# Residual adds moved into PSUM, LayerNorms that read PSUM, and a one-pass masked maximum, on eight cores

## The edit

1. Before the first LayerNorm, PE multiplies X by the identity into `C[b]`, and the transposes of z become products with the identity that accumulate onto it. The VectorE add is gone; the statistics and the normalisation read PSUM.
2. Before the second LayerNorm, the transposes of `yT[b]` open the PSUM group and the products with `GT` accumulate onto them. Here also the VectorE add is gone and statistics and normalisation read PSUM.
3. The masked scores and the negated maximum come from one `tensor_tensor_reduce` for each half (128 x 256), with a scale of -1 and a minimum; the exponential has `scale=-1.0`.
4. The order of the own batches is written out per engine in `ORDER_D` instead of being computed from `CHAIN`. It keeps the order, with the new step `x` first on PE and the new step `sig` on ACT, a sigmoid of one column, ahead of `a1`.
5. `u5` and `u6` are gone, and `zT`, `yT`, `x6aT`, `h0T`, `h1T` lie closer together.

```diff
--- before.py
+++ after.py
@@ -101,8 +101,24 @@
 
 
 
-CHAIN = ["z", "zt", "n5", "yt", "qk", "s", "v", "p", "pv", "wo", "g", "n6", "a0", "u0", "u1", "a1"]
-LAG, UNIT, SECOND, STAGGER = 0, 3, 1.4, 1.5
+ORDER_D = {
...
+    "ACT": [("z", 0), ("z", 1), ("z", 2), ("z", 3), ("yt", 0), ("yt", 1), ("yt", 2), ("yt", 3), ("qk", 0), ("qk", 1),
+        ("qk", 2), ("qk", 3), ("s", 0), ("s", 1), ("s", 2), ("s", 3), ("p", 0), ("p", 1), ("p", 2), ("p", 3),
+        ("a0", 0), ("a0", 1), ("a0", 2), ("a0", 3), ("u0", 0), ("u0", 1), ("u0", 2), ("u0", 3), ("sig", 0),
+        ("a1", 0), ("a1", 1), ("a1", 2), ("a1", 3)],
...
+UNIT, SECOND, STAGGER = 3, 1.4, 1.5
@@ -131,11 +147,17 @@
     return dict(zip(uses[1:], uses[:-1]))
 
 
-def by_clock(steps, units, halves):
-
-    at = [(k + LAG * b, 0, b, steps[name], (b,)) for b in range(OWN) for k, name in enumerate(CHAIN) if name in steps]
+def own_batches(engine, steps):
+
+    for name, b in ORDER_D[engine]:
+        steps[name](b)
+
+
+def by_clock(units, halves):
+
+    at = []
     for s in range(STREAMS):
-        start = len(CHAIN) + LAG * (SB * (s + 1) - 1) + STAGGER * s
+        start = STAGGER * s
         at += [(start + UNIT * u + SECOND * half, 1, s, f, (u, s)) for u in range(units) for half, f in halves]
     for _, _, _, step, which in sorted(at, key=lambda x: x[:3]):
         step(*which)
@@ -228,7 +250,7 @@
         rs = [sb(f"rs{k}", [P, J]) for k in range(NLN)]
         bnE, mvE, veE, rsE = ([sb(f"{n}{s}", [P, SB * J] + k) for s in range(STREAMS)] for n, k in
                               [("bnE", [6]), ("mvE", [2]), ("veE", []), ("rsE", [])])
-        scratch = sb("scratch", [P, 2 * B])
+        scratch = sb("scratch", [P, 2 * B + 1])
         bnH = sb("bnH", [P, HC, B // 2, 6])
         mvH, veH, rsH, scH, shH = (sb(n, [P, HC, k]) for n, k in
                                    [("mvH", 2), ("veH", 1), ("rsH", 1), ("scH", 1), ("shH", 1)])
@@ -298,8 +320,7 @@
 
         QK2, Sc, E2, PT2 = ([Hall[:, 1].rearrange("p (b k q) n -> p b k q n", b=OWN, k=4)[:, b, k, 0:2, :]
                              for b in range(OWN)] for k in range(4))
-        u5, u6, zT, yT, x6aT, h0T, h1T = ([Hall[:, 0, OWN + 7 * b + k, :] for b in range(OWN)] for k in range(7))
-        u5, u6 = ([m.rearrange("p (j d) -> p j d", j=J) for m in k] for k in (u5, u6))
+        zT, yT, x6aT, h0T, h1T = ([Hall[:, 0, OWN + 5 * b + k, :] for b in range(OWN)] for k in range(5))
         R2, x6, y, yb, U1, V2t = ([sb(f"{k}_{i}", [P, J, D]) for i in range(OWN)]
                                   for k in ["R2", "x6", "y", "yb", "U1", "V2t"])
         nmax2, rsum2, rinv2 = (sb(k, [P, OWN, J]) for k in ["nmax2", "rsum2", "rinv2"])
@@ -571,7 +592,7 @@
                 g.wait_ge(dc["x6"], b + 1)
                 g.tensor_copy(X[:, b, :, :], x6[b][:]).then_inc(gc["save"], 1)
 
-            by_clock({"zt": zt, "n5": n5, "g": gg, "n6": n6}, 0, [])
+            own_batches("POOL", {"zt": zt, "yt": n5, "g": gg, "n6": n6})
 
             for s in range(STREAMS):
                 g.wait_ge(e_["st"], s + 1)
@@ -715,7 +736,7 @@
             def s2(b):
                 a.wait_ge(dc["max"], b + 1)
                 for j in range(J):
-                    e = a.activation(E2[b][:, j, :], Sc[b][:, j, :], ACT.Exp, bias=nmax2[:, b, j:j + 1],
+                    e = a.activation(E2[b][:, j, :], Sc[b][:, j, :], ACT.Exp, scale=-1.0, bias=nmax2[:, b, j:j + 1],
                                      accum_out=rsum2[:, b, j:j + 1])
                 e.then_inc(ac["exp"], 1)
 
@@ -749,13 +770,17 @@
                 a.wait_ge(L_dve[s]["c"], u + 1)
                 a.activation(tc[s][:, 0:n_], ct[s][:, 0:n_], ACT.Tanh).then_inc(L_act[s]["tc"], 1)
 
-            by_clock({
-                "z": z, "qk": qk2, "s": s2, "u0": u0,
+            def sig(b):
+
+                a.activation(scratch[:, 2 * B:2 * B + 1], eps[:, 0:1], ACT.Sigmoid)
+
+            own_batches("ACT", {
+                "z": z, "qk": qk2, "s": s2, "u0": u0, "sig": sig,
                 "yt": evac("yt", lambda b: yT[b], lambda b: C[b][:, 0:N]),
                 "p": evac("p", lambda b: PT2[b], lambda b: C[b][:].rearrange("p (k n) -> p k n", k=J)),
                 "a0": evac("a0", lambda b: x6aT[b], lambda b: C[b][:, 0:N]),
-                "a1": evac("a1", lambda b: Hall[:, 0, b, :], lambda b: C[b][:, 0:N], ACT.Relu)},
-                NU, [(0, gates), (1, tanh_c)])
+                "a1": evac("a1", lambda b: Hall[:, 0, b, :], lambda b: C[b][:, 0:N], ACT.Relu)})
+            by_clock(NU, [(0, gates), (1, tanh_c)])
 
         @block.tensor
         def _(pt):
@@ -1002,10 +1027,16 @@
                 mm2(c, c % 2)
 
 
+            def x(b):
+
+                pt.wait_ge(pool["save"], OWN)
+                pt.matmul(two(C[b]), ident[:], X[:, b, :, :], start=True, stop=False, skip_group_check=True)
+
             def zt(b):
                 pt.wait_ge(ac["z"], b + 1)
                 for j in range(J):
-                    mm = pt.transpose(C[b][:, j * P:(j + 1) * P], zT[b][:, j * P:(j + 1) * P], ident[:])
+                    mm = pt.matmul(C[b][:, j * P:(j + 1) * P], zT[b][:, j * P:(j + 1) * P], ident[:], start=False,
+                                   stop=True, skip_group_check=True)
                 mm.then_inc(pc["zt"], 1)
 
             def yt(b):
@@ -1046,7 +1077,13 @@
 
             def gg(b):
                 pt.wait_ge(dc["R"], b + 1)
-                times(b, GT, R2[b]).then_inc(pc["g"], 1)
+                for j in range(J):
+                    rows_ = C[b][:, j * P:(j + 1) * P]
+                    pt.transpose(rows_, yT[b][:, j * P:(j + 1) * P], ident[:])
+                    for c in range(J):
+                        mm = pt.matmul(rows_, GT[:, c, j * P:(j + 1) * P], R2[b][:, c, :], start=False,
+                                       stop=(c == J - 1), skip_group_check=True)
+                mm.then_inc(pc["g"], 1)
 
             def a0(b):
                 pt.wait_ge(dc["x6"], b + 1)
@@ -1088,8 +1125,9 @@
                     for gi, gate in enumerate("ifgo"):
                         mm(gi, Whh, shaped(ht[s], p), False, True).then_inc(L_pe[s], 1)
 
-            by_clock({"zt": zt, "yt": yt, "qk": qk2, "v": v2, "s": s2, "p": p2, "pv": pv, "g": gg, "u0": u0, "a0": a0,
-                      "u1": u1_, "a1": a1}, NU, [(0, gates)])
+            own_batches("PE", {"x": x, "zt": zt, "yt": yt, "qk": qk2, "v": v2, "s": s2, "p": p2, "pv": pv, "g": gg,
+                               "u0": u0, "a0": a0, "u1": u1_, "a1": a1})
+            by_clock(NU, [(0, gates)])
 
             for s in range(STREAMS):
                 pt.wait_ge(L_dve[s]["h"], NU)
@@ -1392,11 +1430,10 @@
 
             def zt(b):
                 d.wait_ge(pc["zt"], b + 1)
-                link(d.tensor_tensor(u5[b], two(C[b]), X[:, b, :, :], ALU.add))
-                stats(4 + b, u5[b], dc["st5"])
+                stats(4 + b, two(C[b]), dc["st5"])
 
             def n5(b):
-                normalise(4 + b, y[b], u5[b], b, gc["rs5"], dc["y"])
+                normalise(4 + b, y[b], two(C[b]), b, gc["rs5"], dc["y"])
 
             def v2(b):
                 d.wait_ge(pc["v"], b + 1)
@@ -1404,8 +1441,10 @@
 
             def s2(b):
                 d.wait_ge(pc["s"], b + 1)
-                link(d.tensor_tensor(Sc[b], C[b][:].rearrange("p (j n) -> p j n", j=J), ScoreBias[:], ALU.add))
-                d.tensor_reduce(nmax2[:, b, :], Sc[b], AX_X, ALU.max, negate=True).then_inc(dc["max"], 1)
+                for j in range(J):
+                    e = d.tensor_tensor_reduce(Sc[b][:, j, :], C[b][:, j * N:(j + 1) * N], ScoreBias[:, j, :], -1.0,
+                                               LARGEST, ALU.add, ALU.min, nmax2[:, b, j:j + 1])
+                    chain(e) if j < J - 1 else e.then_inc(dc["max"], 1)
 
             def wo2(b):
                 d.wait_ge(ac["exp"], b + 1)
@@ -1419,11 +1458,10 @@
 
             def gg(b):
                 d.wait_ge(pc["g"], b + 1)
-                link(d.tensor_tensor(u6[b], two(C[b]), y[b][:], ALU.add))
-                stats(4 + OWN + b, u6[b], dc["st6"])
+                stats(4 + OWN + b, two(C[b]), dc["st6"])
 
             def n6(b):
-                normalise(4 + OWN + b, x6[b], u6[b], b, gc["rs6"], dc["x6"])
+                normalise(4 + OWN + b, x6[b], two(C[b]), b, gc["rs6"], dc["x6"])
 
             def u0(b):
                 d.wait_ge(pc["u0"], b + 1)
@@ -1457,8 +1495,8 @@
                 d.tensor_tensor(dst, shaped(Gt[s][:, 3, :], p), shaped(tc[s], p), ALU.mult)\
                  .then_inc(L_dve[s]["h"], 1)
 
-            by_clock({"zt": zt, "n5": n5, "v": v2, "s": s2, "wo": wo2, "g": gg, "n6": n6, "u0": u0, "u1": u1_},
-                     NU, [(0, cell), (1, hidden)])
+            own_batches("DVE", {"zt": zt, "n5": n5, "v": v2, "s": s2, "wo": wo2, "g": gg, "n6": n6, "u0": u0, "u1": u1_})
+            by_clock(NU, [(0, cell), (1, hidden)])
 
             for s in range(STREAMS):
                 d.wait_ge(e_["t"], s + 1)
```

## The computation

```python
def L1(features, A):                       # ends in a BatchNorm over all 32 x 256 rows
    h = relu(_batchnorm(agg @ W1.T + b1, g1, be1))
    return _batchnorm(h @ W2.T + b2, g2, be2)

def L2(x, mask, pc_mask):                  # both masks are adj
    Q, K, V = x @ Wq + bq, x @ Wk + bk, x @ Wv + bv
    scores = einsum('bnh,bmh->bnm', Q, K) * scale + pc_mask[None] * alpha
    scores = where(mask[None] == 0, -1e9, scores)
    refined = softmax(scores) @ V @ Wo + bo + x
    child_sum = einsum('nm,bmd->bnd', pc_mask, refined)
    return refined + gamma * (child_sum - refined) * is_parent[None, :, None]

def L3(x, adj):
    h = relu(einsum('ts,bsh->bth', adj, x @ Wg0 + bg0))
    h = relu(einsum('ts,bsh->bth', adj, h @ Wg1 + bg1))
    ...                                    # LSTMs over windows of 1, 2, 3 and 4 rows of h, one after another

x = _layernorm(x + L0(x, adj))
x = _layernorm(x + L1(x, adj))             # first LayerNorm touched
x = _layernorm(x + L2(x, adj, adj))        # second LayerNorm touched
x = _layernorm(x + L3(x, adj))
```

## The kernel as it stood

| What | Value |
| --- | --- |
| measured time, median of 3 runs (lowest, highest) | 632.17 us (631.39, 632.99) |
| span of the profiled execution, slowest core | 629.8 us |
| spans of the eight cores | 625.6 to 629.8 us |
| busy in the span: PE, DVE, ACT, POOL | 90%, 66%, 69%, 37% |
| last BatchNorm product ends; coefficients ready | 517.7 us; 520.8 us |
| add, statistics (first LayerNorm) on DVE | 521.9 to 526.4 us |
| y on DVE | 526.4 to 530.0 us |
| masked scores and their maximum on DVE | 536.4 to 541.8 us |
| Exp table load on ACT; first exponential starts | 536.4 to 537.7 us; 537.9 us |
| products with GT on PE | 547.1 to 550.9 us |
| add, statistics (second LayerNorm) on DVE | 548.2 to 552.7 us |
| product of x with A_T on PE | 553.3 to 558.8 us |
| Sigmoid table load on ACT; first gate starts | 566.2 to 567.4 us; 567.5 us |
| granted PE clock, 518 to 523 us | 1.00 |
| granted PE clock, 523.5 to 533 us | 0.50 |
| granted PE clock, 554 to 557 us; 558 to 574 us | 0.50; 1.00 |

### Its profile

One profiled execution on the slowest core, in us unless ns is written; L12 is line 12 of the kernel. 1 busy time (PEld: TensorE's weight loads), 2 busy tenths in 40 slices (PEclk: granted clock), 3 DMA queues, 4 the chain that ended last, 5 costly groups with the idle time before them and its releaser, 6 DMA issues.

```text
span 629.8 us, 14023 instructions; the slowest of 8 cores (625.6 to 629.8 us)
## 1 busy us (share of the span) xinstructions
PE 566.6 (90%) x4438; PEld 450.9 (72%) x4438; DVE 414.9 (66%) x1694; ACT 435.4 (69%) x1195; POOL 230.6 (37%) x451
## 2 busy tenths in 40 slices
PE   4999799889999999999999999999864985989993
PEld 3899788767877777877878778777653433876883
DVE  5521534788889889889888888877853345743435
ACT  1443376979989889989989989989732933537552
POOL 1321433274464465355355446335442004020001
PEclk9999899999999999999999999999987896989987
DMA  8930000011011011011011011000000000000001
GB/s 252 322 101 0 2 2 2 3 35 35 2 36 35 2 35 34 3 35 36 2 35 35 2 35 36 2 2 2 2 1 1 0 1 1 1 0 1 1 2 33
DMA packets 14008, 18.28 MB, mean 29 GB/s; under 512 B 880, under 2 KB 10864, under 8 KB 13296
## 3 DMA queue, kind: packets, MB, share of 16 engines
q1 hardware_dynamic: 13936, 17.40, 9.1%
HBM read 16.87 MB, written 0.52 MB: 28 GB/s over the span
## 4 chain that ended last, share of the span: by engine, by line
PE 59%; DVE 8%; ACT 3%; issue 3%; POOL 2%; POOLq 0%; DVEq 0%; ACTq 0%
PE bank L907 7%; PE bank L1078 6%; PE bank L862 6%; PE bank L997 5%; PE bank L898 4%; PE bank L981 4%; PE bank L957 4%; PE bank L968 4%; PE bank L927 3%; PE bank L854 3%; PE bank L849 2%; PE bank L939 2%; PE bank L922 2%; PE bank L884 2%; PE bank L885 2%
## 5 line engine op out<-in xcount | busy, mean ns | idle before, releaser
L638 ACT ACTIVATE Ex<-bank,nmax 128x256 f32<-128x256 f32 x256 | 119.0, 478 | 43.2 <-DVE nmax L1279 43.2
L1279 DVE CUSTOM_DVE_ANT_0 bank<-bank,MaskBias 128x256 f32<-128x256 f32 x256 | 100.8, 450 | 21.2 <-PE bank L898 21.1
L494 POOL TENSOR_TENSOR ve<-mv,eps 128x2 f32<-128x2 f32 x104 | 22.6, 217 | 164.8 <-DVE mv L1233 163.6
L495 POOL TENSOR_TENSOR rs<-ve,nhalf 128x2 f32<-128x2 f32 x104 | 72.8, 700 | 8.1
L907 PE MATMUL bank<-ident,Ex 128*128 128x128 f32 x512 | 72.6, 275 | 1.6 <-ACT Ex L638 1.3
L651 ACT ACTIVATE PTs<-bank 128x512 f32<-128x512 f32 x128 | 66.6, 628 | 0.7 <-POOL Hall L482 0.7
L907 PEld LDWEIGHTS bank<-ident,Ex 128*128 128x128 f32 x512 | 58.5, 141 | 6.6 <-ACT Ex L638 5.2
L638 ACT ACTIVATION_READ_ACCUMULATOR Ex<-bank,nmax 128x1 f32 x256 | 53.6, 209 | 0.0
L1230 DVE BATCH_NORM_STATS2 bn<-bank 128x6 f32<-128x128 f32 x128 | 31.6, 288 | 18.8 <-PE bank L939 9.3
L482 POOL TENSOR_TENSOR Hall<-rows,Yt 128x512 f32<-128x512 f32 x16 | 20.8, 1302 | 58.6 <-ACT Yt L588 58.6
L862 PE MATMUL bank<-AhT,Xn 128*128 128x256 f32 x128 | 37.9, 420 | 4.2 <-POOL Xn L543 4.1
(11 more groups left out here) (239 smaller groups left out, 1395.1 us busy)
## 6 DMA issues: line engine op xcount, KB each, us to landing
Tring<-in_xT SPq DMA_DIRECT2D x16, 256.0 KB, 3.0
Xring<-in_x SPq DMA_DIRECT2D x16, 256.0 KB, 3.4
Hall<-in_xT SPq DMA_DIRECT2D x1, 2048.0 KB, 19.1
weights<-in_weights SPq DMA_DIRECT2D x1, 1152.0 KB, 10.6
Hall<-in_xT SPq DMA_DIRECT2D x1, 1024.0 KB, 12.9
Wih<-in_L_gnn_WihT SPq DMA_DIRECT2D x1, 1024.0 KB, 20.8
Whh<-in_L_gnn_WhhT SPq DMA_DIRECT2D x1, 1024.0 KB, 23.0
Hall<-in_xT SPq DMA_DIRECT2D x1, 768.0 KB, 8.2
```

What stands on the lines that cost most here:

```text
L495: return g.tensor_tensor(out_, tmp, nhalf[:, 0:n_], ALU.pow)
L638: e = a.activation(Ex[h][:, j, :], Hd[h][:, j * N:(j + 1) * N], ACT.Exp, scale=-1.0, bias=nmax[:, h, j:j + 1], accum_out=rsum[par][:, h, j ...
L1279: e = d.tensor_tensor_reduce(o, o, MaskBias[:, j, :], -1.0, LARGEST, ALU.add, ALU.min, nmax[:, h, j:j + 1])
```

## Measured

Change in run time: -0.79%.

The changed kernel took 626.74 us (median of 5 runs, 625.17 to 627.93). Against the kernel before in the same comparison the ratio is 0.9921, 95% interval 0.9899 to 0.9942: 5.0 us less than 632.17 us. (The ratio leaves disturbed executions out; the plain median of before in that comparison, 632.99 us, does not.)

A forecast was written before the change was run, and what follows sets the result against it. Between about 518 and 568 us, each stage's slowest engine was taken to set its length; terms of -1.3, -0.4, -0.9, 0, -0.65 and -0.5 us summed to -3.75 us, giving 628.4 us, range 626.2 to 630.4 us.

The forecast's parts named there:

- The add of X gone from DVE: First LayerNorm: DVE saves 1.6 us in four pieces, PE passes before the first batch grow some 0.2 us; net -1.3 us.
- The y pass: First LayerNorm: normalising to y, 3.6 us before, gets faster by reading PSUM; -0.4 us.
- The one-pass maximum: Score stage: two passes of 684 and 686 ns become two halves at 450 ns, ScalarE's exponentials the limit; about -0.9 us.
- The second LayerNorm: Second residual add leaves DVE, but eight more PE transposes beside the GT products cost +0.9 us, eating the saving; 0.
- The product of x with A_T: PE's idle gap before it shrinks from 2.5 to about 1.7 us; a quarter of 1.8 us counted, -0.5 us.
- The table load moved into idle time: Sigmoid load of 1.3 us leaves the path between last copy and first gate; half was already hidden, so -0.65 us.

## Review

### Why the prediction was right on the side and the range, and wrong in three terms

The forecast was 628.4 us (626.2 to 630.4), 3.75 us faster; measured were 626.74 us and a ratio of 0.9921 (0.9899 to 0.9942), 5.0 us faster. The side was right, the time lay in the range, the gain was put a quarter too small. Some luck is in this: the cores that kept their clock gained 6.7 us, and if all had, the time would be some 625.5 us by estimate (632.17 less 6.7), below the range. A clock of 0.81 in two cores, of which no term of the sum knew, made up for gains that were put too small.

**The main cause** is the work taken off the path of the core's own four batches, and a clock that TensorE kept. The largest piece of that is in the first LayerNorm: VectorE no longer adds X (-1.5 us), and its eight instructions for y are no longer held up by GpSimd (-0.9 us). From the BatchNorm coefficients to the end, the median core went from 109.1 to 103.4 us: -2.9 us in the first LayerNorm and the products behind it, -1.2 us in scores and exponentials, -1.6 us in a product whose code is unchanged, -0.8 us before the first gate, -0.2 us in the second LayerNorm, +0.3 us in the recurrent stage. (These are medians of each stretch by itself, so they add up to 6.4 and not to the 5.7 us of the median core.) Four undisturbed cores gained 6.7 us; two that were at half clock longer around the first LayerNorm gained 4.7 to 4.8, two in which the granted clock was 0.81 for 15 us gained 3.8 to 4.0, and the slowest core sets the time.

- **The add of X gone from DVE: forecast -1.3, measured -1.53 us** (5.61 to 4.08 us from the coefficients to the first y). Right; the two pieces that were named, -1.6 and some +0.2 us, make -1.4 and not -1.3. In core 0 TensorE's passes ahead of the first batch took 0.27 us longer, and VectorE's steps from there to the first y 1.80 us less. With the first LayerNorm put back alone the stretch was 5.73 us again.
- **The y pass: forecast -0.4, measured -0.93 us** (3.64 to 2.71). This term was put at under half its size, without a reason beyond PSUM as the source. What it missed is the blocking: three of the eight instructions of before took 814 to 907 ns where the median was 340, each while GpSimd added bo to y. With GpSimd held back until all y were there, and DVE unchanged, the pass took 2.11 us (the kernel as a whole was not faster, ratio 1.0014, as the clock fell to 0.81 in four cores). From PSUM an instruction takes longer (402 ns) but is not blocked.
- **The products after y: not in the forecast, -0.42 us**, because the half-clock stretch is over earlier in six of eight cores. In the two where it was not, the stretch took 7.2 us instead of 6.38, and with the first LayerNorm put back it was 6.38 us again.
- **The one-pass maximum: forecast -0.9, measured -1.17 us** (0.16 before the first exponential, 1.01 in them). Right: DVE no longer sets their pace, ScalarE does; its idle time among them fell from 0.8 us to none. With both LayerNorms put back these 1.17 us stayed.
- **The second LayerNorm: forecast 0, measured -0.23 us** at full clock (8.00 to 7.77). Right: eight more transposes make the products with GT 0.87 us longer (3.74 to 4.61 us in core 0; +0.9 was forecast), which eats what DVE saves. At clock 0.81 the stretch is PE's and takes 9.17 us.
- **The product of x with A_T: forecast -0.5, measured -1.56 us.** This was the term with the largest miss: a quarter of the half-clock cost was counted as gained, and all of it was: no core of the changed kernel fell to half clock there. The pause ahead of the product shrank to 1.5 us, further than the 1.7 that were forecast. That the clock is the cause was shown from the kernel before: eight useless transposes that shorten the pause ahead of the product from 2.5 to 1.6 us made the stretch 1.69 us shorter and the kernel 3.0 us faster. But a shorter pause is only one way: with both LayerNorms put back the pause was 2.46 us again and seven of eight cores still kept the clock; with the second alone put back, two of eight did. What decides beside the length of the pause was not found.
- **The table load moved into idle time: forecast -0.65 us, and this step failed.** The first gate comes 0.84 us earlier (a third of the 1.28 us had been hidden, not half), but 0.31 are lost at once to waiting for gate products. And with the load moved the recurrent stage contains, as it did before, a half-clock stretch near 600 us, where the last 96 products take 0.53 us longer; with all of the change but the moved load, that stretch was gone in all eight cores. With the load put back where it was, all else as changed, the kernel took 624.82 us (ratio 0.9897), against 0.9921 with it moved; in the undisturbed cores both need 102.4 us. Moving it bought nothing. The intervals of the two ratios overlap, so that it costs time is not shown.

What stays open: how much of the measured 5.0 us the two LayerNorms bring. In the traces it is 3.3 us in undisturbed cores, yet the kernel with neither had a ratio of 0.9933 (0.9915 to 0.9952), which overlaps with 0.9921. What makes cores fall to the clock of 0.81 is open too. Chance alone it is not: on one chip, a mean clock below 0.96 in two or more cores came in five of 26 executions of the kernel before, in nine of ten with GpSimd's additions held back, and in eight of nine with the second LayerNorm put back. Which core is slowest also hangs on the part ahead of the change: in the two profiled executions it took 517.0 to 520.8 us before and 515.8 to 521.3 us after, depending on the core.

### What to carry to other kernels

Price a change in each stage by what ends it, and then read the granted clock on both sides of every pause of TensorE: a pause that costs the clock can be worth more than the instructions around it (1.6 us here), and a few useless transposes in it can be a gain. Where GpSimd and VectorE both work in SBUF, look at the longest instruction of a group and not at its mean. Hiding a table load is worth what the chain of waits gains, not its length, and a gain of under 1 us ahead of a long TensorE stage can be undone by where that stage's half-clock stretches then fall.

### What the runs showed of the hardware

- The product of x with A_T took 5.4 us when part of it ran at granted clock 0.50 (1.2 GHz), and 3.7 us at 1.00 (2.4 GHz). Before it TensorE had been busy, then idle for 2.46 us; with the same idle time the clock fell in eight of eight cores of the kernel before, in six of eight with the second LayerNorm put back, and in one of eight with both put back.
- A granted clock of 0.81 appeared for 15 us in cores 2 and 3 of the changed kernel, and for more than 40 us in cores 2 to 5 of the kernel before with GpSimd's additions for yb held back, where the recurrent stage took 66.1 to 66.3 us instead of 62.4. The Trainium skill, page "TensorE: Matmul & The Clock Gate", section "Seeing it yourself", describes a limiter that holds TensorE at 13/16 (0.8125) of its clock, and says that it takes the whole die. The level agrees; the reach does not: cores 0 and 1, of the same die as 2 and 3, stayed at 1.00 there, and the measurement decides.
- DVE's 128x128 `tensor_scalar` took 340 ns from SBUF to SBUF, 402 ns from PSUM (409 at most with GpSimd adding beside it), and 814 to 907 ns from SBUF with GpSimd adding beside it.
